# A three-stage decoder block on eight cores, rewritten around in-place splits, row-group scores and staggered rows

**Profiler page.** One profiled execution on the slowest core, in us unless ns is written; L12 is line 12 of the kernel. 1 busy time (PEld: TensorE's weight loads), 2 busy tenths in 40 slices (PEclk: granted clock), 3 DMA queues, 4 the chain that ended last, 5 costly groups with the idle time before them and its releaser, 6 DMA issues. The chain is left out here.

```text
span 227.2 us, 4137 instructions; the slowest of 8 cores (220.8 to 227.2 us)
## 1 busy us (share of the span) xinstructions
PE 195.6 (86%) x1664; PEld 166.8 (73%) x1664; DVE 145.7 (64%) x268; ACT 108.7 (48%) x246; POOL 25.3 (11%) x39
## 2 busy tenths in 40 slices
PE   0139999999999999979989259959999999999893
PEld 0139987988967677868858127948999999967672
DVE  2898595654705478536894960478698594999601
ACT  2247964889966225255744030544483553480300
POOL 2930000113140017000002100030000000000000
PEclk9999999999999999985988955999999999999999
DMA  5988986053530223623310200064617375000001
GB/s 142 214 175 280 233 134 240 17 172 135 159 96 0 92 92 98 190 84 101 117 69 3 92 3 0 0 186 140 199 53 218 134 187 187 0 0 3 27 13 40
DMA packets 8840, 24.57 MB, mean 108 GB/s; under 512 B 1880, under 2 KB 2136, under 8 KB 8822
## 3 DMA queue, kind: packets, MB, share of 16 engines
q1 hardware_dynamic: 8822, 24.32, 37.0%
HBM read 23.85 MB, written 0.46 MB: 107 GB/s over the span
## 5 line engine op out<-in xcount | busy, mean ns | idle before, releaser
L801 DVE TENSOR_TENSOR slot_lo<-raw,slot_hi 128x1024 fp32r<-128x1024 f32 (+1 forms) x40 | 47.9, 1223 | 3.9 <-ACT slot_hi L626 3.8
L86 PE MATMUL bank<-slot_hi,xt_hi 128*112 128x256 f32 (+1 forms) x152 | 49.3, 324 | 1.0 <-DVE xt_lo L881 1.0
L87 PE MATMUL bank<-slot_lo,xt_hi 128*112 128x256 f32 (+1 forms) x152 | 46.8, 308 | 0.0
L88 PE MATMUL bank<-slot_hi,xt_lo 128*112 128x256 f32 (+1 forms) x152 | 46.6, 306 | 0.0
L626 ACT ACTIVATE slot_hi<-raw 128x1024 fp32r<-128x1024 f32 (+1 forms) x40 | 40.5, 1050 | 7.5 <-DMA raw<-in_wk 5.9
L86 PEld LDWEIGHTS bank<-slot_hi,xt_hi 128*112 128x112 f32 x152 | 27.5, 181 | 5.0 <-DVE xt_lo L881 3.4
L88 PEld LDWEIGHTS bank<-slot_hi,xt_lo 128*112 128x112 f32 x152 | 27.5, 181 | 1.8
L87 PEld LDWEIGHTS bank<-slot_lo,xt_hi 128*112 128x112 f32 x152 | 27.5, 181 | 1.7
L86 PE MATMUL bank<-slot_hi 128*128 128x376 f32 (+1 forms) x56 | 21.9, 391 | 0.0
L352 PE MATMUL bank<-ident,xn 112*128 112x112 f32 x24 | 4.5, 334 | 20.0 <-DVE xn L816 20.0
L87 PE MATMUL bank<-slot_lo,slot_hi 128*128 128x376 f32 (+1 forms) x56 | 20.2, 360 | 0.0
(11 more groups left out here) (115 smaller groups left out, 391.8 us busy)
## 6 DMA issues: line engine op xcount, KB each, us to landing
raw<-in_f SPq DMA_DIRECT2D x16, 512.0 KB, 4.2
raw<-in_g SPq DMA_DIRECT2D x8, 512.0 KB, 5.6
raw<-in_wk SPq DMA_DIRECT2D x2, 512.0 KB, 7.2
raw<-in_wq SPq DMA_DIRECT2D x2, 512.0 KB, 10.5
work<-in_wv SPq DMA_DIRECT2D x2, 512.0 KB, 7.2
raw<-in_xk SPq DMA_DIRECT2D x2, 512.0 KB, 9.5
raw<-in_xv SPq DMA_DIRECT2D x2, 512.0 KB, 5.2
raw<-in_wo SPq DMA_DIRECT2D x2, 512.0 KB, 4.4
```

The source lines that it names most:

```text
L86: pe.matmul(out, w[0], m[0], start=start, stop=False)
L87: pe.matmul(out, w[0], m[1], start=False, stop=False)
L88: return pe.matmul(out, w[1], m[0], start=False, stop=stop)
L801: dve.tensor_tensor(lo, src, f32(hi), ALU.subtract).then_inc(s["split_lo"], 1)
```

**Starting point.**

| what | value |
|---|---|
| time, median of 2 runs | 229.43 us (229.22 to 229.64) |
| the profiled execution's own time, and its span | 229.37 us, 227.2 us |
| cores | 220.8 to 227.2 us, granted TensorE clock 0.954 to 0.977 |
| busy: PE, PEld, DVE, ACT, POOL | 195.6, 166.8, 145.7, 108.7, 25.3 us |
| PE, share of the span | 86% |
| chain that ended last: PE, DVE, issue, ACT | 25%, 13%, 3%, 2% |
| from HBM | 23.85 MB |

**Task.**

```python
def _layernorm(x, eps=1e-05):
    m = jnp.mean(x, axis=-1, keepdims=True); v = jnp.var(x, axis=-1, keepdims=True)
    return (x - m) / jnp.sqrt(v + eps)

# x (16, 112, 512), ctx (16, 375, 512), all float32; 16 heads of 32
def self_attention(x):
    q, k, v = heads(x @ Wq.T), heads(x @ Wk.T), heads(x @ Wv.T)
    q_r, k_r, v_r = q @ Wdown, k @ Wdown, v @ Wdown
    attn = softmax(q_r @ k_r.T / sqrt(32))
    return merge((attn @ v_r) @ Wup) @ Wo.T

def cross_attention(h, ctx, mask):
    q, k, v = heads(h @ Wq.T + bq), heads(ctx @ Wk.T + bk), heads(ctx @ Wv.T + bv)
    scores = where(mask > 0.5, clip(q @ k.T / sqrt(32), -50, 50), -50)
    delta = clip(rs, 0, 0.3) * (merge(softmax(scores) @ v) @ Wo.T + bo)
    return _layernorm(delta) * gamma + beta

def ffn(h):                                   # W1, W3 (2048, 512), W2 (512, 2048)
    return fwht(silu(h @ W1.T) * (h @ W3.T)) @ W2.T      # Walsh-Hadamard over 2048

x = x + self_attention(_layernorm(x))
x = x + cross_attention(_layernorm(x), ctx, mask)
x = x + ffn(_layernorm(x))
```

**Change tried.** Cut to its core; every engine's order of work is new.

- Splits in place: a weight lands in the low half of its slot and is split there; there are eight slots and no raw buffers. The transfer now waits until the slot's former weight has been used (`FREE`). The first transfers wait for earlier ones to land.
- The self projections of queries and keys and the cross projection of queries use the weights as they come, in plain fp32, one matmul per block.
- The self scores of a head are small fp32 matmuls on 32 rows of the array, four heads side by side, where block-diagonal keys stood. The maximum is subtracted by VectorE, one exp serves four heads, and VectorE sums.
- The two batch rows go through the cross part one behind the other, and the feed-forward items are five chunks of row 0, five of row 1, three and three. One pass with 512 columns serves both weights of a chunk.
- The output bias is copied into its bank by ScalarE (448 columns); TensorE adds the other 64.
- Matmuls of ones run before the first transposes; ScalarE's queue issues the first small transfers; a small Silu runs ahead of the first gate.

```diff
-TS = 4
+TS = 5
-        slots = [[sb(f"slot{n}_{part}", [P, KC * D], F32R) for part in ("hi", "lo")] for n in range(6)]
-        raw = [sb(f"raw{n}", [P, KC * D]) for n in range(2)]
+        slots = [[sb(f"slot{n}_{part}", [P, KC * D], F32R) for part in ("hi", "lo")] for n in range(SLOTS)]
+        raw = [over(f"raw{n}", f"slot{n}_lo", 0, [P, KC * D]) for n in range(SLOTS)]
+        plain = {"wq": raw[0], "wk": over("wk_plain", "slot0_hi", 0, [P, KC * D]), "xq": raw[7]}
...
+FREE = {"xo": (("q_ready", 2), ("k_ready", 2)), "f0": (("v_ready", 2),), "f1": (("ck_ready", 8),), "f2": (("y1_ready", 2),),
+        "f3": (("cv_ready", 3),), "f4": (("cq_ready", 2),), "f5": (("cv_ready", 6),), "f6": (("cv_ready", 6),),
+        "f7": (("y2_ready", 2),), "g0": (("rows_ready", TS + 1),), "g1": (("rows_ready", TS + 2),),
+        "g2": (("rows_ready", TS + 3),), "g3": (("rows_ready", TS + 4),)}
...
+            def project_plain(name, mts, out, ready):
+                w = plain[name][:].rearrange("p (c d) -> p c d", c=KC)
+                for o, mt in enumerate(mts):
+                    for c in range(KC):
+                        if mts[0] == 0 and o == 0 and c % 2 == 0:
+                            pe.wait_ge(arrived[name, c // 2], 16)
+                        last = pe.matmul(out[:, o * PT:(o + 1) * PT], w[:, c, mt * P:(mt + 1) * P], x32[:, c], start=c == 0, stop=c == KC - 1)
+                last.then_inc(s[ready], 1)
...
-            def scores(u):
-                three_pass(pe, bank[u % 4][0:T, 0:QT], both(xt, slice(None), mt, slice(j * T, (j + 1) * T)),
-                           [part[:, mt, j].rearrange("p h t -> p (h t)") for part in bd], True, True).then_inc(s["sc_ready"], 1)
+            def scores(us):
+                for mt in range(KC):
+                    for u in us:
+                        j, h = u // HQ, u % HQ
+                        r, tokens = slice(DH * h, DH * (h + 1)), slice(j * T, (j + 1) * T)
+                        last = pe.matmul(bank[h][0:T, mt * T:(mt + 1) * T], qs[r, mt, tokens], ks[r, mt, tokens], start=True, stop=True)
...
-                    pe.matmul(out, ones_row, bo_row, start=True, stop=False)
+                pe.wait_ge(s["bo_done"], j + 1)
+                pe.matmul(out[:, QT:D], ones[0:1, :], bo[0:1, QT:D], start=False, stop=False, skip_group_check=True)
...
-                for which in range(2):
-                    split_ready(f"f{c}", which)
-                    w = chunk(c, which)
-                    for kc in range(KC):
-                        last = three_pass(pe, bank[p % 4][0:T, which * HC:(which + 1) * HC], both(xt, slice(None), kc, slice(j * T, (j + 1) * T)),
-                                          both(w, slice(None), kc), kc == 0, kc == KC - 1)
+                split_ready(f"f{c}")
+                for kc in range(KC):
+                    last = three_pass(pe, bank[p % 4][0:T, :].rearrange("t (two d) -> t two d", two=2),
+                                      both(xt, slice(None), kc, slice(j * T, (j + 1) * T)), both(chunk(c), slice(None), kc), kc == 0, kc == KC - 1)
...
+            pe.wait_ge(s["ones_done"], 1)
+            multiply_ones(WARM[0])
             pe.wait_ge(s["ident_in"], 16)
             for j in range(NB):
                 transpose_x(0, j, bank[6 + j])
+                multiply_ones(WARM[1 + j])
...
+            cross_scores(0)
+            context_values(1, 0, bank[7])
+            cross_scores(1)
+            cross_attend(0)
+            transpose_x(1, 1, bank[6])
+            context_values(1, 1, bank[7])
+            cross_scores(2)
+            cross_attend(1)
+            cross_query(1, bank[6])
+            cross_attend(2)
+            context_values(1, 2, bank[7])
+            cross_scores(3)
+            cross_output(0)
+            cross_scores(4)
+            cross_attend(3)
+            cross_scores(5)
+            cross_attend(4)
             transpose_x(2, 0, out_bank(0, 1))
+            cross_attend(5)
             for p in range(len(ITEMS)):
+                if p == TS - 1:
+                    transpose_x(2, 1, out_bank(1, 1))
                 up_rows(p)
+                if p == 1:
+                    cross_output(1)
...
+            def output_bias(j):
+                act.wait_ge(s["on_done"], 2 * j + 1)
+                act.activation(out_bank(j, 0)[0:T, 0:QT], bo[:, 0:QT], ACT.Copy).then_inc(s["bo_done"], 1)
```

More of the change, by code:

```diff
@@ L44 @@
 PIECES = FT // W2T
-UNITS = NB * KC
-TS = 4
-ITEMS = [(j, c) for block in range(2) for j in range(NB) for c in range(TS * block, TS * block + TS)]
+UNITS = NB * HQ
+TILES = NB * KT
+TS = 5
+ITEMS = [(j, c) for block in range(2) for j in range(NB) for c in range(*((0, TS), (TS, CHUNKS))[block])]
 LEVELS = [(width, j, n) for block in range(2) for j in range(NB)
@@ L116, in sb, with over @@
             return nc.alloc_sbuf_tensor_at(name, shape, dt, offset=home[name])
-        def over(name, first, shape, dt=F32):
-            return nc.alloc_sbuf_tensor_at(name, shape, dt, offset=home[first])
+        def over(name, first, at, shape, dt=F32):
+            return nc.alloc_sbuf_tensor_at(name, shape, dt, offset=home[first] + 4 * at)
         def sem(name):
@@ L168, in build @@
[L168 to L183, removed]
@@ new lines, in build @@
+        on = stage[:, 12800:12800 + 2 * PT].rearrange("p (b h t) -> p b h t", b=2, h=2)
+        bo = stage[0:T, 13376:13376 + D]
+        fly = [stage[:, n * FT * PT:(n + 1) * FT * PT].rearrange("p (f t) -> p f t", f=FT) for n in range(2)]
+        hid = [over("hid_hi", "stage", 2 * FT * PT, [P, FT, PT], F32R), over("hid_lo", "stage", FT * PT, [P, FT, PT], F32R)]
+        rows_h = stage[0:T, 10752:10752 + 2 * HC].rearrange("t (i n) -> t i n", n=HC)
+        gs = stage[0:T, 11264:11264 + 2 * HC].rearrange("t (b n) -> t b n", b=2)
@@ L191, in context, with chunk @@
             return [part[:, 0:KC * SE].rearrange("p (c s) -> p c s", c=KC) for part in slots[SLOT[f"ctx{n}"]]]
[L193 to L204, removed]
+        def chunk(c):
+            return [part[:].rearrange("p (two c d) -> p c two d", two=2, c=KC) for part in slots[SLOT[f"f{c}"]]]
         def halves(name, half):
+            src = raw[SLOT[name]]
             if name[:3] == "ctx":
                 r = slice(2 * half, 2 * half + 2)
-                src = source(name)[:, 0:KC * S].rearrange("p (c s) -> p c s", c=KC)[:, r]
-                return [src] + [part[:, r, 0:S] for part in context(int(name[3]))]
+                return [a[:, 0:KC * SE].rearrange("p (c s) -> p c s", c=KC)[:, r, 0:S] for a in [src] + slots[SLOT[name]]]
             r = slice(half * KC * D // 2, (half + 1) * KC * D // 2)
[L213 to L225, removed]
+            return [a[:, r] for a in [src] + slots[SLOT[name]]]
         block = scope.enter_context(nc.Block())
@@ L232, in load @@
             def load(name):
-                before = STAGED[STAGED.index(name) - 2] if name in STAGED[2:] else None
+                for sem_name, value in FREE.get(name, ()):
+                    sp.wait_ge(s[sem_name], value)
                 for half in range(2):
[L237 to L243, removed]
+                    if name in ROW_PARTS:
@@ L249, in load @@
-                        continue
+                            sp.dma_start(dst[DH * mt:DH * (mt + 1), two], src[:, two, mt]).then_inc(arrived[name, half], 16)
+                    elif name[:3] == "ctx":
+                        src = dram[name].rearrange("p (c s) -> p c s", c=KC)[:, 2 * half:2 * half + 2]
+                        sp.dma_start(halves(name, half)[0], src).then_inc(arrived[name, half], 16)
                     else:
                         n = KC * D // 2
-                        dst = source(name)[:, half * n:(half + 1) * n]
@@ L258, in _ @@
+            load("wq")
+            sp.wait_ge(x_in[1], 16)
             load("wk")
-            load("wq")
-            sp.wait_ge(s["zeroed"], 2)
-            for g in range(HQ):
-                r = slice(DH * g, DH * g + DH)
-                sp.dma_start(down_bd[r, r], dram["wdown_t"]).then_inc(s["diag_in"], 16)
-                sp.dma_start(up_bd[r, r], dram["wup"]).then_inc(s["diag_in"], 16)
+            for half in range(2):
+                sp.wait_ge(arrived["wq", half], 16)
             load("wv")
+            for half in range(2):
+                sp.wait_ge(arrived["wk", half], 16)
@@ L267, in _ @@
             load("ctx0")
+            for half in range(2):
+                sp.wait_ge(arrived["wv", half], 16)
+            load("xk")
             for dst, name in ((bq[:], "bq"), (bk[:], "bk"), (mask[:], "mask")):
@@ L343, in split_ready, with multiply_ones @@
             def split_ready(name, half=None):
-                for h in range(2) if half is None else (half,):
-                    pe.wait_ge(s["split_lo"], lo_count(name, h))
+                pe.wait_ge(s["split_lo"], split_count(name, 1 if half is None else half))
+            def multiply_ones(times):
+                for _ in range(times):
```

(227 more changed lines are left out.)

651 lines of the change are left out of this document (272 added, 379 removed).

**Outcome.** Change in run time: -7.5%.

The rewritten kernel takes 212.22 us (median of 11 runs, 211.25 to 215.15) beside 229.63 us before (10 runs): a ratio of 0.9255, 95% interval 0.922 to 0.929, 17.4 us less. In some executions of any of these kernels the cores of one die show a lower clock and the time is some per cent longer; the ratios and comparisons here leave those out. Its profiled execution took 210.69 us, with a span of 208.9 us; the cores lie between 204.4 and 208.9 us at granted clocks of 0.963 to 0.984.

What follows compares the result with a forecast made beforehand. The prediction took TensorE, busy 86% of the span, as the bound through its columns, idle time and clock. Its terms summed to -18.5 us, from 229.4 to 211 us, range 204 to 219.

Steps and rivals of the forecast that it cites:

- The middle: From 96.5 to 142 us: staggered rows let row 0 finish its delta under row 1's scores, -10 us.
- The caution: Between 96.5 and 142 us: only 5.5 of 9.3 us idle and 4.5 of 10.5 us clock loss counted as won.
- The start: Up to the first projection's 27 passes: no split, transposes not behind one, warm-up matmuls; -4 us wait, -3 us pace.
- Plain fp32 passes: Three projections: 0.39 us for 224 columns against three passes of 0.11, about +3 us.
- Row-group scores: Self scores: sixteen small matmuls take 1.32 us, 2.6 for both rows, against some 4.8 before; -2 us.
- Output bias: One fp32 pass of 512 columns, 1.97 us in the chain, becomes mostly ScalarE's; two rows, -2.5 us.
- One pass for two weights: Feed-forward items: half the instructions but the same 45 us of columns, so no gain.
- The fear of late transfers: Late 512 KB halves stop TensorE at several slots, 5 us each, and its clock falls: about 236 us; slower 0.04.

**Why the prediction was right in its total and not in its parts.**

The forecast was 211 us (204 to 219) and the kernel takes 212.2, where it took 229.6 before. The main cause was named: the staggering, in which one batch row's cross part runs under the other's. With the two rows put side by side again and all else left, the rewritten kernel took 231.6 us instead of 212.2, about the time of the kernel before. But the forecast was too small by some 8 us for the middle of the kernel and left out an end that became 6.3 us longer. That these two nearly cancelled is luck.

- **What bounds it.** The forecast took TensorE as the bound, through its columns, its idle time and its clock: this held. Of the 18.3 us between the two spans, 15.5 are idle time, and 4.1 are low clock while it worked (9.1 us before, 5.0 after). Its work at full clock is about the same (186.5 and 187.8 us), though 7.2 us of it are now matmuls of ones that only fill a wait.
- **The middle, forecast as -10 us, half of what was there to win.** This is the term that was mis-sized. From the last self sums to the last feed-forward item the length fell from 122.2 to 104.4 us, 17.8 less. Idle time in it fell from 12.8 to 2.9 us and the low clock from 10.1 to 1.8 (some of it lay in the idle time). About half of that low clock before stood on three of the eight cores alone, the slowest among them. The caution was wrong: when row 0's delta runs under row 1's scores, the hole of 7.1 us before the first feed-forward item closes, and little low clock is left (the mean in this part was 0.92 before and 0.98 after).
- **The end, not in the sum at all.** The forecast put nothing for it. It became 6.3 us longer: 5.9 us without work for TensorE, then passes of 512 columns at 0.43 us each instead of 0.23. Groups of five and three items leave only three items of row 1 to cover row 0's last levels, high parts and splits. On ScalarE the copy for the second last item waits behind them, and TensorE's matmul on that copy stood ahead of the last product. Moving this one matmul gave nothing certain (211.2 us); groups of four took the stretch from the last item to the last matmul from 31.4 to 28.2 us (25.3 before), but the time only to 210.5, because a wait of 4.9 us came in the middle.
- **The start, forecast as -4 us of waiting and -3 us of pace, before the dearer plain passes.** The size was near: queries and keys, the fold of the queries taken out, are finished 4.2 us sooner (30.1 against 27.4 less 1.5), beside the -7 and the some +2 of the plain passes of these two projections. The reason given was wrong. The transposes did not stand behind a split; they waited for the normalised rows. GpSimd was zeroing the two block-diagonal buffers (7.10 to 13.2 us), and VectorE's normalisation of the second row, which takes 0.55 us, took 6.29 beside it. With the zeroing moved in the old kernel, nothing else changed, that kernel took 0.986 of its time, about 3.2 us less. The new scores need no such buffers. The warm-up matmuls, counted in for 3 us of pace, are worth nothing measurable: without them the rewritten kernel took 212.0 to 213.5 us. With them, 14 of the first 16 plain passes still go at 0.52 us instead of 0.38: 2.0 us lost, beside 3.0 before. The Trainium skill, page "SBUF — State Buffer", section "Who interferes with whom", says that GpSimd and a VectorE instruction in a two-port mode, which `tensor_scalar` can enter, take a shared pair of ports as an exclusive lock: whichever starts first has it for its whole instruction, and the other waits in full. The trace agrees with the full wait, 6.29 us beside two memsets of 3.08; that this instruction was in such a mode no run here shows.
- **Plain fp32 passes, +3 us.** A block of 224 columns takes 0.38 us at the full pace (3.03 for eight), as counted.
- **Row-group scores, -2 us.** These small matmuls stand in the chain as 0.98 us for the sixteen of row 0 and 0.97 for each half of row 1's, 2.9 in all beside the forecast 2.6; the self part is 2.8 us shorter once the moved fold is taken off.
- **Output bias, -2.5 us.** TensorE's fp32 pass of 512 columns had 3.2 us of busy time in both rows, its rest of 64 columns has 0.7. The 1.97 us that the forecast read for one row lies in a stretch of low clock (131.0 to 141.3 us), so a part of this term is counted in the clock of the middle as well.
- **One pass for two weights, 0 us.** Items stand 3.36 us apart where it was 3.42, 1 us over sixteen: the columns count, not the instructions. The Trainium skill, page "TensorE: Matmul & The Clock Gate", section "Back-to-back issue gap", gives for an isolated matmul a distance proportional to the columns plus 2.5 ns; 0.12 us for 256 and 0.23 for 512 agree in the proportion. For a sustained stream of passes with 512 columns the same section gives about 131 ns; here they stand 0.23 us apart, and the measurement decides.
- **The fear of late transfers.** The forecast's way to a slower kernel was a transfer that comes late because its slot is released late. It did not come true: behind the query weight, none of TensorE's listed waits is for a transfer.

**What to carry to other kernels.**

Look at the places where the engine that bounds the kernel waits for one long dependent chain (softmax sums, output, two normalisations, transposes), and give it the other row's work there; count the full idle time and the full clock loss around it as the stake: here both went together, 12.8 us idle to 2.9 and 10.1 us of low clock to 1.8. Cut both traces at the same points of the bounding engine's program and give every stage a term, the last one too: grouping the work for the middle changed what covers the end. And before you give a reason for a wait, look for an instruction that is far longer than its twin (6.29 us beside 0.55) and for what another engine does in just that stretch.

**What the runs showed of the hardware.**

- VectorE's normalisation began 0.09 us after GpSimd's first memset and ended only after the second, which began at 10.12 us: a queue of GpSimd memsets held VectorE over the border between them. It was so on all eight cores (6.29 or 6.30 us). A TENSOR_TENSOR of VectorE was not held: with the memsets moved later, one ran beside a memset in 1.23 us.
- Eight small score matmuls, two heads side by side on the rows of the array, took as long (0.97 us) as sixteen with four heads side by side (0.98 us).
- The granted clock reads 1.00 from 15.84 to 21.84 us in the kernel before, while passes of 224 columns stand 0.21 to 0.22 us apart; from 21.9 us on they stand 0.11 apart. At the start the distance of the passes told the pace, and the clock's column did not.
- A stretch at the lower of TensorE's two clock levels (1.2 of 2.4 GHz) followed holes in TensorE's work in the middle and at the end, and it cost more behind a longer one: on the slowest cores 1.7 us of clock went with a hole of 2.7 us and 3.4 with one of 5.9 in the rewrite, and 5.1 with the hole of 7.1 in the kernel before. Behind holes of 2.4 to 2.9 us some cores have no such stretch.
- But not all low clock had a hole ahead of it: the slowest core of the kernel before lost another 5.1 us between 75.9 and 126.2 us (clock 0.90), where its longest wait was 1.0 us. In the same window five of the eight cores, with the same waits, read 0.99 to 1.00, and their spans are 5.2 to 6.4 us shorter (220.8 to 222.0 against 227.2 us). What sets them apart stays open. So part of what the time won is that no core of the rewrite has this loss.
